# Reordered start of a two-FFN, one-scan kernel: first token tile alone, ranks inside the first down product, first scatter by pairs

**Trace summary.** One profiled execution on the slowest core, in us unless ns is written; L12 is line 12 of the kernel. 1 busy time (PEld: TensorE's weight loads), 2 busy tenths in 40 slices (PEclk: granted clock), 3 DMA queues, 4 the chain that ended last, 5 costly groups with the idle time before them and its releaser, 6 DMA issues.

```text
span 509.7 us, 11548 instructions
## 1 busy us (share of the span) xinstructions
PE 502.2 (99%) x4636; PEld 418.6 (82%) x4637; DVE 316.9 (62%) x601; ACT 153.8 (30%) x322; POOL 228.9 (45%) x205
## 2 busy tenths in 40 slices
PE   8999999999999999999999999999999999999997
PEld 6999996568978999557899889975599999955696
DVE  3835337213757999998678399999977432512225
ACT  1111122221155445453112643455521112222210
POOL 1050000502316999996363389999920560000032
PEclk9999999999999999999999999999999999999999
DMA  7957999501405455640121644655200231210012
GB/s 228 390 220 288 399 389 329 181 26 44 134 29 137 122 131 149 147 117 19 53 73 53 137 82 119 160 133 153 56 22 2 84 111 41 78 42 15 19 53 84
DMA packets 39639, 64.38 MB, mean 126 GB/s; under 512 B 4864, under 2 KB 22784, under 8 KB 39584
## 3 DMA queue, kind: packets, MB, share of 16 engines
q1 hardware_dynamic: 27264, 37.00, 25.9%
q10 hardware_dynamic: 9088, 18.09, 9.5%
q0 software_dynamic: 3232, 8.53, 5.3%
HBM read 46.95 MB, written 16.65 MB: 125 GB/s over the span
## 4 chain that ended last, share of the span: by engine, by line
PE 86%; DMA 6%; DVE 3%; POOL 2%; issue 2%; SPq 1%; ACT 0%; POOLq 0%; DVEq 0%
PE ps L516 39%; PE ps L543 20%; PE ps L531 14%; PE ps L556 7%; DMA bcb<-bc_rows 2%; PE ps L567 2%; PE ps L562 2%; DMA xg_rows<-region,pos 1%; DMA w_gu<-in_su 1%; POOL xg_rows L963 1%; DMA bc_rows<-hh 1%; PE ps L708 1%; SPq L373 1%; POOL region L1001 1%; DVE ps L1082 0%
## 5 line engine op out<-in xcount | busy, mean ns | idle before, releaser
L516 PEld LDWEIGHTS ps<-xnp,w_gu 128*128 128x128 f32 x1280 | 147.7, 192 | 8.5 <-issue 5.4
L516 PE MATMUL ps<-xnp,w_gu 128*128 128x128 f32 x1280 | 151.1, 276 | 2.1 <-DVE xres L1052 1.8
L1037 DVE SCALAR_TENSOR_TENSOR hb<-hb,ps 128x640 f32<-128x640 f32 x68 | 55.5, 816 | 126.1 <-ACT hb L790 126.0
L543 PE MATMUL ps<-w_dn,hb 128*128 128x256 f32 x520 | 121.4, 380 | 0.0
L543 PEld LDWEIGHTS ps<-w_dn,hb 128*128 128x128 f32 x520 | 94.6, 190 | 10.6
L790 ACT ACTIVATE hb<-ps 128x640 f32<-128x640 f32 x68 | 47.7, 701 | 171.1 <-PE ps L516 157.2
L516 PEld LDWEIGHTS ps<-xt,w_gu 128*128 128x128 f32 x800 | 92.4, 192 | 1.1 <-issue 0.2
L516 PE MATMUL ps<-xt,w_gu 128*128 128x128 f32 x800 | 92.8, 275 | 0.0
L1082 DVE TENSOR_TENSOR_SCAN ps<-ps,region 128x512 f32<-128x512 f32 x64 | 78.3, 1223 | 8.3 <-POOL region L1001 7.3
L1015 POOL TENSOR_TENSOR xna<-xna,hh 128x512 f32<-128x512 f32 x64 | 81.7, 1278 | 2.1 <-DVE hh L1087 2.1
L981 POOL DMA_INDIRECT region<-yg_rows,pos x32 | 30.5, 955 | 111.0 <-DMA yg_rows<-ob 91.0
(11 more groups left out here) (103 smaller groups left out, 273.7 us busy)
## 6 DMA issues: line engine op xcount, KB each, us to landing
bcb<-bc_rows SPq DMA_DIRECT2D x22, 512.0 KB, 5.2
region<-bc_rows SPq DMA_DIRECT2D x10, 512.0 KB, 5.1
w_gu<-in_wg ACTq DMA_DIRECT2D x7, 640.0 KB, 9.8
w_gu<-in_wu ACTq DMA_DIRECT2D x7, 640.0 KB, 11.1
w_dn<-in_wd ACTq DMA_DIRECT2D x7, 640.0 KB, 13.0
xg<-xg_rows SPq DMA_DIRECT2D x20, 128.0 KB, 4.9
yg_rows<-ob SPq DMA_DIRECT2D x20, 128.0 KB, 3.9
xg_rows<-bcb SPq DMA_DIRECT2D x1, 2176.0 KB, 13.3
```

Source lines behind the costliest of these rows:

```text
L516: last = nc.tensor.matmul(gup(p)[:, c * P:(c + 1) * P], w_gu4[:, e, k, c * P:(c + 1) * P], x, start=(k == 0), stop=(k == KC - 1))
L543: ins = nc.tensor.matmul(outp(p), hb[:, p, c * P:(c + 1) * P], w_dn4[:, e, c, :], start=(c == 0), stop=(c == IC - 1))
L1037: nc.vector.scalar_tensor_tensor(out=h, in0=h, scalar=1.0, in1=gup(p)[:, 0:I], op0=ALU.add, op1=ALU.mult).then_inc(s_a, 1)
```

**Timings so far.**

| what | value |
|---|---|
| median of 3 runs | 510.88 us |
| profiled execution | 511.61 us, span 509.7 us |
| PE busy | 502.2 us (99%) |
| DVE, POOL, ACT busy | 316.9, 228.9, 153.8 us |
| PE busy in 0 to 42 us | 39.52 us |
| PE busy in 42 to 120 us | 78.00 us |
| TensorE passes of the fill (L697) in 3 to 4 us, in 7 to 8 us | 3, 6 |
| chain that ended last | PE 86%, DMA 6%, DVE 3%, POOL 2% |

**Reference program.**

```python
def ffn(x):                       # xt: tokens x 256, 8 experts, top 2, 2 shared, inner width 640
    scores = sigmoid(xt @ w_router.T)
    topk_w, topk_i = top_k(scores, 2); topk_w /= topk_w.sum(-1)
    comb = scatter(topk_w at topk_i)
    expert_out = (silu(xt @ wg.T) * (xt @ wu.T)) @ wd.T      # per expert
    out = einsum('te,teh->th', comb, expert_out)
    return out + sum over shared j of (silu(xt @ sg[j].T) * (xt @ su[j].T)) @ sd[j].T
x = x + 0.5 * ffn(layernorm(x))
x = x + scan(layernorm(x))        # selective scan over 256 steps, 16 states, 256 channels, plus D * x
x = x + 0.5 * ffn(layernorm(x))
```

**Change tried.** The schedule no longer begins with a normalisation of all four tiles. Inside the step "start", tile 0 is loaded, normalised, turned and evicted alone; its first eight gate and up columns are made, then tiles 1 to 3 are turned, then its last two columns, the router's product and most of tile 1's columns. The turning of the logits moves into tile 1's columns, and the rank matmuls from tile 1's columns into the down product of tile 0, after its second chunk. On VectorE, hidden(0) goes ahead of the logits and hidden(1) behind the rows' positions. SyncE issues x tile 0, ident, x tiles 1 to 3, the first gate and up weights, five constants, then the down weights. The fill falls from 12 to 6 matmuls. In the first scatter the second half's tiles wait each for the pair of writes of one earlier tile, where all four writes of the first half were waited for. Some values of the counting semaphores change with it, and one VectorE wait uses another semaphore.

```diff
 OVER_CLEARED = (ROWS - OVER_ROW) // P
 STEPS = 16
 
-FILL = 12
+FILL = 6
 
 
 
...
 
 S1, S2, S3 = SEG_TILES, 2 * SEG_TILES, 3 * SEG_TILES
 SCHEDULE = [
-    ("N1", "P", 0), ("N2", "P", 0), ("T", "P", 0), ("start",), ("ranked", 0, 0), ("S", 0, 0), ("S", 0, 1),
-    ("second", 0), ("table", 0), ("tiles", 1, 4), ("N1", "P", 1), ("N2", "P", 1), ("tiles", 4, 7), ("T", "P", 1),
+    ("start",), ("ranked", 0, 0), ("S", 0, 0), ("S", 0, 1),
+    ("second", 0, 0), ("table", 0), ("tiles", 1, 4), ("N1", "P", 1), ("N2", "P", 1), ("tiles", 4, 7), ("T", "P", 1),
     ("tiles", 7, 8), ("R1", 1), ("scored and ranked", 8, 1), ("second", 8, 1), ("decay",), ("table", 1),
     ("S", 1, 0), ("S", 1, 1), ("tiles", 9, S1 - 3), ("O", 0), ("G", 0),
     ("tiles", S1 - 3, S1 - 2), ("C", 0, 0, 2), ("tiles", S1 - 2, S1 - 1), ("C", 0, 2, 3), ("first", S1 - 1),
...
             g, u, d, k = (wg_in, wu_in, wd_in, e) if e < E else (sg_in, su_in, sd_in, e - E)
             return ((w_gu4[:, e, :, 0:I], g[k]), (w_gu4[:, e, :, I:GU], u[k]), (w_dn4[:, e, :, :], d[k]))
 
+        def scattered(engine, s):
+            if s == 0:
+                for semaphore in s_sc_ahead:
+                    engine.wait_ge(semaphore, 2 * 16)
+                engine.wait_ge(s_sc[s], N_SC // 2)
+            else:
+                engine.wait_ge(s_sc[s], N_SC)
+
         def result_zeros(engine, s):
             if s % 2 == 0:
                 engine.wait_ge(s_clr[2], 16)
...
         @block.sync
         def _(sp):
 
-            sp.dma_start(xres[:, 0:TT, :], x_in[0:HALF, :].rearrange("(t p) h -> p t h", p=P)).then_inc(s_xin, 16)
-            for dst, src in ((ident[:, :], ident_in), (wr[:, :, :], wr_in), (keys[:, :, :], keys_in),
-                             (upper[:, :], upper_in), (slots[:, :], slots_in), (plan[:, :], plan_in)):
+            gate, up, down = weights_of(E)
+            sp.dma_start(xres[:, 0, :], x_in[0:P, :]).then_inc(s_xin, 16)
+            sp.dma_start(ident[:, :], ident_in).then_inc(s_ident, 16)
+            sp.dma_start(xres[:, 1:TT, :], x_in[P:HALF, :].rearrange("(t p) h -> p t h", p=P)).then_inc(s_xin1, 16)
+            sp.dma_start(gate[0], gate[1]).then_inc(s_w[E][0], 16)
+            sp.dma_start(up[0], up[1]).then_inc(s_w[E][1], 16)
+            for dst, src in ((wr[:, :, :], wr_in), (keys[:, :, :], keys_in), (upper[:, :], upper_in), (slots[:, :], slots_in),
+                             (plan[:, :], plan_in)):
                 sp.dma_start(dst, src).then_inc(s_cst, 16)
-            for k, (dst, src) in enumerate(weights_of(E)):
-                sp.dma_start(dst, src).then_inc(s_w[E][k], 16)
+            sp.dma_start(down[0], down[1]).then_inc(s_w[E][2], 16)
             sp.wait_ge(s_zero, 1)
             sp.dma_start(xg_dram[0].rearrange("(p a) h -> p a h", p=P),
                          zeros.rearrange("p (a h) -> p a h", a=1).to_broadcast([P, CLEARED, H])
...
                     if router is not None:
                         turn_logits(router)
                     gate_up(n + 1, free[n + 1], 2, 4)
-                if ranks is not None:
-                    rank(ranks)
                 if kind_of(n) == "mixed":
                     pe.wait_ge(s_h, n + 1)
                     turn_hidden(hb[:, q, :], hidden_turned(q)).then_inc(s_tr6, 1)
...
                 with pe.Else():
                     pe.sem_inc(s_none, 1)
 
+            def turn_normed(which, k, t):
+                pe.wait_ge(s_xn, TT * k + t + 1)
+                for d in range(KC):
+                    at = (t // 2 * 4 + d * 2 + t % 2) * P
+                    last = nc.tensor.transpose(both_banks[:, at:at + P], xn[which][:, t, d * P:(d + 1) * P], ident[:, :])
+                return last
+
             pe.wait_ge(s_zero, 1)
             pe.wait_ge(s_ones, 2)
             for _ in range(FILL):
                 nc.tensor.matmul(gup(0)[:, 0:H], ones[:, :], zeros, start=True, stop=True)
-            pe.wait_ge(s_cst, 16 * N_CST)
+            pe.wait_ge(s_ident, 16)
             for step in SCHEDULE:
                 kind = step[0]
                 if kind == "T":
                     k = NORM[step[1:]]
                     banks_free()
                     for t in range(TT):
-                        pe.wait_ge(s_xn, TT * k + t + 1)
-                        for d in range(KC):
-                            at = (t // 2 * 4 + d * 2 + t % 2) * P
-                            last = nc.tensor.transpose(both_banks[:, at:at + P],
-                                                       xn[step[1]][:, t, d * P:(d + 1) * P], ident[:, :])
+                        last = turn_normed(step[1], k, t)
                         if t % 2 == 1:
                             last.then_inc(s_xnp, 1)
-                    held[:] = [(s_xnt, 2 * (k + 1))]
+                    held[:] = [(s_xnt, 1 + 2 * (k + 1))]
                 elif kind == "R1":
                     score(step[1])
                 elif kind == "start":
+                    turn_normed("P", 0, 0).then_inc(s_xnp0, 1)
                     weights_in(E, 0)
+                    pe.wait_ge(s_xnt, 1)
+                    gate_up(0, None, 0, IC)
                     weights_in(E, 1)
-                    pe.wait_ge(s_xnt, 2 * NORM["P", 0] + 1)
-                    gate_up(0, None, 0, 2)
+                    gate_up(0, None, IC, 8).then_inc(s_gate, 1)
+                    for t in range(1, TT):
+                        last = turn_normed("P", 0, t)
+                        if t % 2 == 1:
+                            last.then_inc(s_xnp, 1)
+                    gate_up(0, None, 8, 2 * IC).then_inc(s_up, 1)
+                    pe.wait_ge(s_cst, 16 * N_CST)
                     score(0)
-                    gate_up(0, None, 2, 4)
+                    first_use(1, 0)
+                    first_use(1, 1)
+                    gate_up(1, None, 0, 4)
                     turn_logits(0)
-                    gate_up(0, None, 4, 8).then_inc(s_gate, 1)
-                    gate_up(0, None, 8, 2 * IC).then_inc(s_up, 1)
+                    gate_up(1, None, 4, 8).then_inc(s_gate, 1)
                 elif kind == "X1":
                     h = step[1]
-                    pe.wait_ge(s_xnt, 2 * (NORM["A", h] + 1))
+                    pe.wait_ge(s_xnt, 1 + 2 * (NORM["A", h] + 1))
                     banks_free()
                     for d in range(KC):
                         for t in range(TT):
...
                                                    state_banks[:, b, :].rearrange("p (d t) -> p d t", d=KC), ACT.Copy)
                         ins.then_inc(s_xnt, 1)
                 elif kind == "start":
+                    turned_tiles = xnp[:, 0, :, :].rearrange("p d (t m) -> p d t m", t=TT)
+                    banks = both_banks.rearrange("p (b d t m) -> p b d t m", b=2, d=KC, t=2)
+                    act.wait_ge(s_xnp0, 1)
+                    nc.scalar.activation(turned_tiles[:, :, 0, :], banks[:, 0, :, 0, :], ACT.Copy).then_inc(s_xnt, 1)
+                    tanh(0)
+                    act.wait_ge(s_xnp, 1)
+                    nc.scalar.activation(turned_tiles[:, :, 1, :], banks[:, 0, :, 1, :], ACT.Copy).then_inc(s_xnt, 1)
+                    act.wait_ge(s_xnp, 2)
+                    nc.scalar.activation(xnp[:, 0, :, 2 * P:4 * P], state_banks[:, 1, :].rearrange("p (d t) -> p d t", d=KC),
+                                         ACT.Copy).then_inc(s_xnt, 1)
                     exponentials(0)
-                    tanh(0)
                 elif kind == "decay":
                     act.wait_ge(s_par, 48)
                     nc.scalar.activation(aneg[:, :], aneg[:, :], ACT.Exp).then_inc(s_alog, 1)
...
 
             for step in SCHEDULE:
                 kind = step[0]
-                if kind == "N1":
-                    pool.wait_ge(s_var, NORM[step[1:]] + 1)
+                if kind == "start":
+                    pool.wait_ge(s_var, 1)
+                    nc.gpsimd.tensor_tensor(rs[:, 0:1], ve[:, 0:1], mhalf[:, 0:1], ALU.pow).then_inc(s_pow, 1)
+                    pool.wait_ge(s_var, 2)
+                    nc.gpsimd.tensor_tensor(rs[:, 1:TT], ve[:, 1:TT], mhalf[:, 1:TT], ALU.pow).then_inc(s_pow, 1)
+                elif kind == "N1":
+                    pool.wait_ge(s_var, NORM[step[1:]] + 2)
                     nc.gpsimd.tensor_tensor(rs[:, :], ve[:, :], mhalf[:, :], ALU.pow).then_inc(s_pow, 1)
                 elif kind == "S":
                     s, part = step[1:]
                     if part == 1:
-                        pool.wait_ge(s_sc[s], N_SC // 2)
+                        if s > 0:
+                            pool.wait_ge(s_sc[s], N_SC // 2)
                     elif s < 2:
                         pool.wait_ge(s_clr[s], 16)
                     elif s == 2:
...
                             pool.wait_ge(s_gat[t], 2 * 16 * s)
                     pool.wait_ge(s_dest, s + 1)
                     for t in range(part * (TT // 2), (part + 1) * (TT // 2)):
```

(76 more changed lines are left out.)

**Effect.** The edit hardly moved the run time (-0.29%).

The changed kernel takes 509.78 us, the median of 20 runs (509.03 to 512.22), against 511.22 us for the kernel before (20 runs, 510.6 to 513.53). The ratio is 0.9971, interval [0.9962, 0.9979]: 1.44 us or 0.3% faster. At full clock the changed kernel takes 509.76 us (19 runs) and the kernel before took 511.03, 511.15 and 511.19 us in the three sets of runs made beside the experiments, so the gain is then about 1.3 to 1.4 us. The profiled execution took 509.95 us, span 508.2.

A forecast was written before the change was run, and what follows sets the result against it. TensorE, busy 502 of 509.7 us, bounds: start about 3.4 us earlier, less about 1.0 turning and 0.5 stall, 1.7 to 2.1 at tile 2; with the 0.37 wait gone, about 2.1 gained: 508.8 us, range 507.6 to 510.4.

The forecast's parts named there:

- The start: At the kernel's start: first gate matmul at 7.3 to 7.8 us instead of 11.02, about 3.4 us earlier.
- The ranks as a stall: In tile 0's down product: TensorE waits for the routing chain of 3.8 us; about 0.5 us is lost.
- The rows: At the first routed tile: scattered rows land about 2.5 us sooner and TensorE's 0.37 us wait at 41.82 vanishes.
- From there to the end: After the scattered rows: TensorE stays bound, so the gain of about 2.1 us reaches the end.
- The danger I named: Late expert weights or rows: each first use waits, gain lost and more, 512.0 us; slower by over 0.5%, chance 0.05.

**Why the prediction was right, and the step that failed.**

The prediction was 508.8 us in a range of 507.6 to 510.4, a gain of about 2.1 us, within 0.5% as the likeliest case. Measured: 509.78, a gain of 1.44 us, 0.3%. The direction, the range and the likeliest case hold; one step failed.

**The main cause of the gain.** TensorE bounds the kernel (499.5 us busy of 508.2). Once its stream of columns runs, the one wait that both kernels have before 60 us is for the first routed tile's rows, which are scattered to memory and loaded back. It turns these rows at 40.65 us instead of 41.82: 1.17 us. The largest single part comes from SyncE's new order of issues, which sends the first weights some 2 us sooner and with them all the traffic behind. With that order alone put into the kernel before, the second half of the scatter began at 32.14 us instead of 33.31, TensorE's wait for the rows was gone, and the kernel took 510.41 us against 511.27 (ratio 0.9978, [0.9962, 0.9994]): 0.86 of the 1.44 us, of which its trace shows 0.47 at the rows. With the scatter's wait by pairs alone the rows were loaded at 38.11 us (38.46 in the changed kernel), TensorE came no earlier than its own work let it, and the median moved by 0.15 us over all runs, and by 0.71 over those at full clock (a granted clock of 0.999 or more), both within their scatter. Neither part brings the whole 1.17 us, which takes an earlier TensorE and earlier rows. Added one after another, the three parts bring the turning of the rows forward by 0.47 us (order), 0.43 (new start, turned at 40.92) and 0.27 (pair wait) in single traces, and the medians at full clock go from 511.03 to 511.19 us over 510.41 and 510.18 to 509.76. The sets of 9 to 19 runs scatter over 0.8 to 1.5 us each, so the two last steps are estimates. The new start without SyncE's order was not run.

**The start: right.** I expected the first gate matmul at 7.3 to 7.8 us and it is at 7.46. I expected that the second weight half, the up weights, would no longer bind; in the changed kernel's trace it does not. But it is close. In the trace with the wait for all four writes put back, TensorE began at 7.02 us and waited for the up weights until 9.73, and with 0.8 MB of later transfers moved behind the rows it waited 0.99 us for the gate weights and began at 8.23. The normalised first tile was ready at 5.67, not 6.4: its x had landed by 2.90 instead of 3.3, and one tile's power took GpSimd 0.57 us where four took 1.04. TensorE was in its fill until 6.7 and could not use that.

**The ranks as a stall: right.** A stall of 0.5 us at the rank matmuls was expected, 0.68 is shown. Turning three tiles inside the stream was put at 1.0 us and takes 0.82. The lead at tile 2 was to be 1.7 to 2.1 us and is 23.57 - 21.72 = 1.85. Of the 1.71 us between this and the 3.56 at the first gate matmul these two are 1.50; the other 0.2 us I cannot place. The positions of the rows were to come as before, and the first scatter write is 0.33 us later (24.26 against 23.93).

**The rows: the step that failed.** I expected them some 2.5 us sooner, so that TensorE's wait of 0.37 us would vanish. They came 1.1 us sooner, and the wait grew to 1.05. The 2.5 us were the two issues that a pair wait does not sit out, with a landing of 5.07 us as before. The traces give the rest of the sum. The last write waited for was issued at 25.74 us instead of 27.97, 2.23 us sooner (0.33 having gone to the later positions). It needed 5.69 us to land instead of 5.07, and from its landing to GpSimd's next write 0.76 us passed instead of 0.27, for a reason that the traces do not show. That leaves 2.23 - 0.62 - 0.49 = 1.12.

The wrong idea was that the landing takes a fixed time from the issue. It depends on the traffic around it. In the changed kernel the pair, issued at 25.74, landed at 31.43 us; with the wait for all four put back, the fourth write, issued at 28.36, landed at 31.78. So with the traffic already sooner, the pair wait moved the turning of the rows by 0.27 us only. On the kernel before it moved the second half of the scatter by 1.52 us, from 33.31 to 31.79. With the 1.9 MB of expert 0's weights held back the pair landed in 2.42 us, at 28.92; the held weights then slowed the later writes (4.73 and 4.30 us), and the time was that of the changed kernel, 509.77 us. With 0.8 MB of later transfers moved behind the rows, no wait between the halves was left, the rows were loaded at 36.64, TensorE did not wait for them, and it kept its whole lead of 1.05 us at tile 2. That shows what cut the lead, but no time was won by it: the median was 509.63 us against 509.78, and the execution traced lost 0.99 us to late gate weights and 1.23 us to ScalarE. So both parts of the change shorten one and the same wait: alone on the kernel before, SyncE's order brings the second half of the scatter to 32.14 us and the pair wait brings it to 31.79, and together, in the changed kernel, it is at 32.19.

**From there to the end: nearly right, in part by luck.** The lead of 1.17 us became 1.5 us of span. The 0.3 us on top comes where the scan starts: there the first broadcast load of B and C landed in 5.11 us after and 5.57 before. Over the eight traces such loads took 4.95 to 5.97 us, so I put this down to the executions and not to the change. Without it the two profiled executions would differ by 1.2 us, and I had not foreseen it. The danger I named, that later expert weights would be late for their tiles, did not occur. With the 0.8 MB moved behind the rows another one did: a ScalarE held in a weight issue, which cost TensorE 1.23 us.

The Trainium skill, DMA: Bandwidth & Descriptors, section "Issuing engines are not separate DMA queues", says that transfers started by the scalar, sync or gpsimd engine run on the same 16 DMA engines and interleave. The traces agree: a GpSimd scatter write landed in 5.69 us while SyncE's weights moved at 410 GB/s and in 2.39 us afterwards.

The same page of the Trainium skill, section "Queues, rings and completion order", says, of transfers issued by SyncE and ScalarE, that a completion increment is a strongly ordered write that lands only after every earlier write of its DMA engine. That would fit a pair and a foursome that are reported almost together, at 31.43 and 31.78 us, if it holds for GpSimd's scatter writes too. No run here tells, and none separates late data from a late signal; this stays open.

**What to carry to other kernels.**

When an engine is given an earlier start, follow the next thing it has to fetch before counting the lead as won: here 1.85 us was left after the start, and the scattered rows let 1.17 through. A landing time read in a stretch of full DMA traffic belongs to that traffic. Waiting for fewer writes there brought the second half of the scatter 1.52 us sooner in the kernel before, and 0.38 us once the traffic had been moved forward, where 2.5 was expected. Starting all of the traffic sooner brought it 1.17 us and paid in time. Moving 0.8 MB that nobody needs yet brought the rows 1.8 us sooner and paid nothing, as other waits took its place. And two changes that shorten the same wait do not add up, so each is to be run alone.

**What the runs showed of the hardware that I had not expected.**

- A DMA issue can hold its engine. In the changed kernel SyncE needed 5.30 us to issue a 16 KB transfer behind 4.1 MB of weights and zeros (7.24 us before). With that small transfer moved away, the weight issue that took its place needed 5.28 us. With 0.8 MB of traffic moved to 37 us, one of ScalarE's weight issues at 62.06 us took 2.78 us (2.65 in the kernel before with the same move, 0.63 to 1.59 in the six other traces), and a ScalarE copy that TensorE needed stood behind it. Why the move should lengthen that issue is not shown.
- The fill matmuls take longer early on than later ones, by a different amount in each execution: 12 passes of 128x256 took 4.46, 4.90, 5.24 and 5.46 us in four traces of kernels with the same fill, 0.37 to 0.46 us each, against 0.216 us for down passes of that size later. The granted clock stands at 1.00 in all those stretches. The first tile is turned when the fill ends, at 6.07 us in the shortest case and 7.03 in the longest. In the longest this moved tile 2 from 21.72 to 22.49 us; in the shortest the wait for the up weights took the gain back (21.79).
- One execution differs from another by about as much as the two kernels do: 19 of the 20 runs of the changed kernel spread over 1.3 us, and the kernels differ by 1.44.
